# Nine zeroings of the states by TensorE at the start, and another order of VectorE's and ScalarE's work in each step

**Trace summary.** One profiled execution on the slowest core, in us unless ns is written; L12 is line 12 of the kernel. 1 busy time (PEld: TensorE's weight loads), 2 busy tenths in 40 slices (PEclk: granted clock), 3 DMA queues, 4 the chain that ended last, 5 costly groups with the idle time before them and its releaser, 6 DMA issues.

```text
span 1200.7 us, 21458 instructions
## 1 busy us (share of the span) xinstructions
PE 1176.4 (98%) x7016; PEld 1027.6 (86%) x7016; DVE 911.1 (76%) x1859; ACT 679.3 (57%) x1466; POOL 579.5 (48%) x629
## 2 busy tenths in 40 slices
PE   6899999999999999999999999999999999999998
PEld 5788888888888888888888888888888888888886
DVE  8867877778877778777778777788777787777874
ACT  7655555654566555556555565555565555655553
POOL 2644455535444545455454545454554445553534
PEclk9999999999999999999999999999999999999999
DMA  5111110111101111101111001111011111011000
GB/s 195 36 44 54 44 54 18 44 52 48 48 20 51 44 52 44 52 17 52 44 52 44 33 37 44 52 44 52 17 52 44 52 44 45 25 44 52 26 35 36
DMA packets 29796, 55.39 MB, mean 46 GB/s; under 512 B 2384, under 2 KB 3024, under 8 KB 29776
## 3 DMA queue, kind: packets, MB, share of 16 engines
q1 hardware_dynamic: 28800, 54.53, 12.5%
q10 hardware_dynamic: 976, 0.60, 0.2%
HBM read 38.35 MB, written 16.78 MB: 46 GB/s over the span
## 4 chain that ended last, share of the span: by engine, by line
PE 72%; DVE 19%; issue 7%; ACT 1%; DVEq 0%; POOL 0%; POOLq 0%; ACTq 0%
PE f_ps L1222 43%; DVE mix L916 8%; PE y_ps L1222 8%; PE s_ps L1460 6%; PE a_ps L1222 4%; DVE act L916 3%; DVE g L1043 3%; PE x_ps L1399 2%; PE f_ps L1256 2%; PE b_ps L1429 2%; DVE xkT_lo L832 2%; DVE ypick L1005 1%; PE a_ps L1394 1%; PE b_ps L1366 1%; PE a_ps L1366 1%
## 5 line engine op out<-in xcount | busy, mean ns | idle before, releaser
L1005 DVE TENSOR_TENSOR ypick<-x_ps,pick 128x256 f32<-128x256 f32 x192 | 80.8, 421 | 210.9 <-PE x_ps L1399 210.8
L419 POOL TENSOR_TENSOR v_lo<-v,v_hi 128x512 fp32r<-128x512 f32 x64 | 82.6, 1291 | 200.7 <-ACT v_hi L528 200.7
L434 POOL TENSOR_TENSOR actT_lo<-act,actT_hi 128x512 fp32r<-128x512 f32 x64 | 92.1, 1440 | 171.5 <-ACT actT_hi L661 170.4
L528 ACT ACTIVATE turn<-a_ps 128x256 f32<-128x256 f32 x192 | 73.1, 381 | 173.7 <-PE a_ps L1394 173.7
L1222 PE MATMUL f_ps<-xkT_hi,wfk_lo 128*128 128x256 f32 x512 | 151.6, 296 | 0.0
L1222 PE MATMUL f_ps<-xkT_lo,wfk_hi 128*128 128x256 f32 x512 | 144.6, 283 | 0.0
L1222 PE MATMUL f_ps<-xkT_hi,wfk_hi 128*128 128x256 f32 x512 | 144.5, 282 | 0.0
L916 DVE SCALAR_TENSOR_TENSOR mix<-xt,rest_mu,mix 128x256 f32<-128x256 f32 x128 | 142.3, 1152 | 0.8 <-ACT mix L528 0.8
L440 POOL TENSOR_TENSOR o<-o,g 128x512 f32<-128x512 f32 x62 | 85.5, 1379 | 98.2 <-DVE o L1056 98.2
L1222 PE MATMUL f_ps<-wr_hi,xrT_lo 128*128 128x512 f32 x256 | 112.6, 440 | 0.0
L1222 PE MATMUL f_ps<-wv_hi,xnT_lo 128*128 128x512 f32 x256 | 108.2, 423 | 4.0 <-DVE g L1043 1.1
(11 more groups left out here) (206 smaller groups left out, 3454.8 us busy)
## 6 DMA issues: line engine op xcount, KB each, us to landing
x_in<-x SPq DMA_DIRECT2D x32, 512.0 KB, 3.3
x_res<-x SPq DMA_DIRECT2D x32, 512.0 KB, 4.1
out<-o SPq DMA_DIRECT2D x64, 256.0 KB, 2.0
stage<-Wv_t SPq DMA_DIRECT2D x2, 512.0 KB, 7.4
g<-Wfk_t SPq DMA_DIRECT2D x2, 512.0 KB, 10.8
x_res<-Wfv_t SPq DMA_DIRECT2D x2, 512.0 KB, 13.8
gate_r<-Wr_t SPq DMA_DIRECT2D x1, 512.0 KB, 11.7
o<-Wr_t SPq DMA_DIRECT2D x1, 512.0 KB, 12.6
```

The costliest lines, as they stand in the source:

```text
L419: nc.gpsimd.tensor_tensor(v[t.par][1][:, j], v32, v[t.par][0][:, j].bitcast(F32), ALU.subtract).then_inc(v_lo, 1)
L434: nc.gpsimd.tensor_tensor(actT[1][:, half], act32[:, half], actT[0][:, half].bitcast(F32), ALU.subtract).then_inc(act_lo, 1)
L528: return nc.scalar.activation(out_, in_, ACT.Copy, **kw)
L1005: V.tensor_tensor(ypick, x_ps[:, 0:C].unsqueeze(1).to_broadcast([P, 2, C]), pick[:, i - 1], ALU.mult).then_inc(picked, 1)
```

**Old kernel.**

| what | value |
|---|---|
| time, median of 3 | 1200.53 us (1199.99 to 1201.1) |
| the profiled execution | 1202.5 us, its span 1200.7 us |
| PE busy | 1176.4 us (98%) |
| DVE busy | 911.1 us (76%) |
| ACT busy | 679.3 us (57%) |
| POOL busy | 579.5 us (48%) |
| PE before the first zeroing of the states | 3.19 us idle |
| PE before the first eight transposes (start 9.27 us, 1.97 us long) | 4.86 us idle |
| PE before the first keys-and-queries matmul (start 14.28 us) | 1.33 us idle |

**Computes.**

```python
xn = _layernorm(x)
# recurrence on h = layernorm(xn) * gamma + beta; keys, queries (64), values (512) are linear in h
def step(W, qkv):
    q_t, k_t, v_t = qkv
    y_t = W q_t
    W = W - 0.01 * (W k_t - v_t) k_t^T
    return W, y_t
s = xn + ys
xr = mu_r * xn + (1 - mu_r) * xn_prev ; xk = mu_k * xn + (1 - mu_k) * xn_prev
g = silu(sigmoid(xr @ W_r.T) * (square(relu(xk @ W_k.T)) @ W_v.T))
out = x + s * g
```

**Modification.** In every step ScalarE squares the second half of the activation straight after the third turned block, where it stood behind the key part, the states' high part, the transposed rows' high part and the fourth turned block; the fourth turned block goes ahead of the states' high part, and the first tanh ahead of the rows' high part. VectorE takes the low part of the second state behind the fifth pick, and the second gated product ahead of the second half of the gate's mix. TensorE zeroes both states seven times where it did once, and twice more ahead of the first tile's step.

```diff
--- before.py
+++ after.py
@@ -705,25 +705,23 @@
                 if main:
                     relu(t, 1)
                     turned_blocks(t, 3)
+                    squared(t, 1)
                 if nxt:
                     key_part(n)
+                if main:
+                    turned_blocks(t, 4)
                 if prev:
                     s_high(p, 1)
+                if main:
+                    tanh_r(t, 0)
                 if nxt:
                     xn_high(n)
-                if main:
-                    turned_blocks(t, 4)
-                    squared(t, 1)
-                if nxt:
                     key_high(n, 0)
                 if main:
-                    tanh_r(t, 0)
                     turned_blocks(t, 5)
-                if main:
                     tanh_r(t, 1)
                 if nxt:
                     key_high(n, 1)
-                if nxt:
                     gate_part(n)
                 if main:
                     turned_blocks(t, 6)
@@ -1117,12 +1115,13 @@
                 if main:
                     pick_factors(t, 4)
                 if prev:
-                    s_low(p, 1)
                     y_added(p, 1)
                 if nxt:
                     key_mix(n, 0)
                 if main:
                     pick_factors(t, 5)
+                if prev:
+                    s_low(p, 1)
                 if nxt:
                     key_mix(n, 1)
                 if main:
@@ -1134,9 +1133,10 @@
                 if nxt:
                     key_low(n, 1)
                     gate_mix(n, 0)
+                if main:
+                    gated_mix(t, 1)
+                if nxt:
                     gate_mix(n, 1)
-                if main:
-                    gated_mix(t, 1)
 
             first = Tile(0, 0)
             block_masks()
@@ -1628,13 +1628,18 @@
                 kv_half(t, 1, 0)
                 kv_half(t, 1, 1)
 
+            def zero_states(times):
+                for _ in range(times):
+                    for i in range(2):
+                        nc.tensor.matmul(s_ps[i], s_hi[i][:, 0:P], s_hi[i], start=True, stop=False,
+                                         skip_group_check=True)
+
             pe.wait_ge(dve_zero, 1)
-            for i in range(2):
-                nc.tensor.matmul(s_ps[i], s_hi[i][:, 0:P], s_hi[i], start=True, stop=False,
-                                 skip_group_check=True)
+            zero_states(7)
             for j in range(J):
                 xn_transposes(Tile(0, 0), j)
             bias_through_beta(0)
+            zero_states(2)
             first_step(Tile(0, 0))
             for t in range(1, FIRST):
                 step(Tile(0, t))
```

More of the change, by code:

```diff
@@ L1136, in step @@
                     gate_mix(n, 0)
-                    gate_mix(n, 1)
                 if main:
                     gated_mix(t, 1)
+                if nxt:
+                    gate_mix(n, 1)
             first = Tile(0, 0)
```

**Predicted.** TensorE, busy for 98% of the span, was taken to bound the kernel. 1200.5 less 8.4 (loop) and 1 (start) gave 1191.1, taken as 1192 us since the loop's gain may not be whole; 8 times in 10 between 1186 and 1200.5.

**Effect.** Slower: a run takes 0.83% more time than it did.

The changed kernel takes 1210.39 us (median of four, 1209.86 to 1211.03) against 1200.32 us: a ratio of 1.0083, 95% interval 1.0066 to 1.0101. It is 10.1 us slower, where 8.3 us faster was forecast. The profiled execution took 1209.89 us with a span of 1208.1 us; the one of before took 1202.5 us with 1200.7 us, so these two traces differ by 7.4 us. The traced execution of the kernel before was 2.2 us slower than its median, and that of the changed kernel 0.5 us faster than its own.

The account below looks back on a forecast made before the run.

Parts of the forecast that it names:

- 8.4 us from the loop: Loop, turn from tile to tile: removing TensorE's 0.28 us wait in each of 30 steps gains 8.4 us.
- 1 us from the start: Kernel start: 16 added matmuls raise TensorE's clock before the rows come; about 1 us gained, perhaps 1 us in all.
- The step that failed: Loop, VectorE's mix: earlier squaring takes GpSimd's low activation part out of its 3.67 us stretch; tile's end some 0.4 us earlier.
- The wait for the gated product: Values' first matmul: could start at 644.36, starts at 644.64 after VectorE's second product g; 0.28 us per step.
- its other side: Transposes of kq: copy delayed 0.6 us, each step loses 0.1 to 0.2 us, about 1204 us; slower by over 0.2%: 0.10.

**Why the prediction was wrong.**

The forecast was 1192 us (1186 to 1200.5), 8.4 us from the loop and 1 us from the start. Measured was 1210.39 us against 1200.32 us.

**The main cause of the loss.** In every step the first matmuls of the recurrence's sixth level on TensorE (the sixth couple) wait 0.58 us for VectorE's sixth pick (642.26 us where 641.68 was possible), and the transpose behind them loses 0.11 us more. The pick comes late because the two VectorE instructions straight ahead of it, which mix the second half of the feed-forward keys' input (mix), take 3.77 us together, where each takes 0.48 us when nothing disturbs it. The first begins 0.16 us after GpSimd has begun the low part of the next tile's transposed rows (xnT_lo, 2.21 us) and lasts until that ends; the second lasts until GpSimd's product of output and gate (o, 1.48 us) ends. Two moves of the change brought this about together: ScalarE's new order starts xnT_lo just as mix is due, and the low part of the second state, 0.6 us of VectorE, now stands ahead of mix and pushes it behind that start. With the state's low part moved from before those pieces to behind the sixth pick, the kernel takes 1190.42 us and a step 36.24 us, instead of 1210.39 and 36.92 us. With the state's low part left where the change put it and the second chunk's output on GpSimd cut to 8 of its 512 columns (the others are left out), it takes 1190.82 us. So it is not the 0.6 us of the state's low part as such, but the GpSimd instruction that mix is thereby pushed onto.

The Trainium skill, page "SBUF — State Buffer", section "Who interferes with whom", says that a VectorE instruction with two SBUF inputs contends with a GpSimd instruction that reads SBUF, and that the later to issue is blocked fully until the other ends. By that rule the traces agree: mix reads two tensors in SBUF and took 2.33 us beside xnT_lo, while the sixth pick, with one of its two inputs in PSUM, took 0.41 us beside a GpSimd instruction too.

**The step that failed** is the one that said that squaring earlier takes GpSimd's low part of the activation (actT_lo, 1.30 us) out of the stretch of mix, so that VectorE reaches the tile's end 0.4 us earlier and makes up for the later copy of the keys and queries (kq). actT_lo did leave the stretch, but mix took 3.77 us where it had taken 3.67, and the sixth pick came 4.63 us behind the fifth instead of 3.93. The wait at the transposes of kq was not quite made up either: 0.14 us of it came in each step. The forecast looked only at the instruction that left and not at what mix meets instead, and it never placed the state's low part, which the change puts straight ahead of mix. ScalarE's new order starts xnT_lo just as mix is due; the 0.6 us of the state's low part then decides whether mix gets in before xnT_lo (pieces of 0.87 us together, with the call moved away) or behind it. The loss needs both: with ScalarE's order put back and all else as changed, a step takes 36.57 us, the same as before, because mix then meets actT_lo first and ends with xnT_lo, as it did. The new order of ScalarE with the state's low part in its old place was not run.

**The wait for the gated product.** The forecast said that the values' first matmul waits 0.28 us in each step for VectorE's second gated product, and that the new order takes this away. The wait was there and did go: that matmul follows the pair into x_ps by 0.14 us where it was 0.51, so it was 0.37 us. The 0.28 came of counting 0.23 us for the pair, behind which the next matmul in fact starts after 0.14. As a gain by itself it was wrong. With only the gated product moved ahead, the kernel took 1202.51 us beside 1201.16, ratio 1.0003 (0.9993 to 1.0013) over all runs, and a wait of 5.8 us in 30 places stood at the transposes of kq, behind ScalarE's copy; by the starts of the matmuls it is 0.35 us a step. That is the mechanism the prediction named as its other side, with a loss of 0.1 to 0.2 us per step; here it cancelled the gain and cost nothing more. Where ScalarE's new order is in the kernel, the wait at the transposes of kq is 0.14 us and not 0.35. With the state's low part out of the way a step is 0.33 us shorter than before, and 30 steps make 9.9 us, near the 8.4 us forecast. That nearness is in part luck: the 0.33 is 0.37 won at the values, 0.14 lost at the transposes of kq, and 0.10 won at a place that the forecast did not name, the first matmul with actT_lo. It had stood 0.12 us behind the fifth transpose, and with the earlier squaring it stands 0.02 to 0.03 us behind it.

**The start** was forecast at 1 us; the zeroings alone brought the second tile forward by 2.4 us in the trace, and the median by 1.1 us (ratio 0.9983, 0.9974 to 0.9993). The first eight transposes take 1.09 us instead of 1.97 and the matmuls of the first keys and queries follow each other by 0.12 us instead of 0.21. Read from this spacing (256 columns in 0.21 us are 1.2 columns per ns, and 0.12 us is the spacing in the loop), they ran at the clock level of 2.4 GHz instead of 1.2. The fourteen zeroings themselves last 0.80 us at the longest and 0.39 us, as in the loop, at the shortest. The Trainium skill, page "TensorE: Matmul & The Clock Gate", section "Part 1: The HAM clock gate (the "warmup" mystery)", says that the throttled state is the default and that activity releases it; the spacing agrees, since only matmuls without use were added. The mechanism was as forecast, its size larger.

**The sum.** Loop -8.4 forecast, +10.6 in the traces; start -1 forecast, -3.3 in the trace of the changed kernel. The traces differ by 7.4 us and the medians by 10.1 us, since the traced execution of the kernel before was 2.2 us above its median, and the zeroings alone gained 0.8 to 3.1 us over all runs. The direction was lost in the loop: in each step 0.69 us lost at the sixth couple and 0.14 at the transposes of kq, against 0.37 and 0.10 won. The strongest contrary case named was the later copy of kq, with 1204 us; the wait for the sixth pick was not named at all.

**What to carry to other kernels.**

When a reordering moves an instruction of VectorE with two SBUF inputs, lay it beside GpSimd's queue and ask in the middle of which GpSimd instruction it will begin: here it ended within 0.3 us of the end of that one, and a second such instruction within 0.3 us of the end of the next. A call of 0.6 us that is put ahead of it can cost nothing or the length of a whole GpSimd instruction, according to where that boundary falls. Take a wait away only after following the queue of the engine that inherits the delay, since a gain at one bank can stand again as a wait one hand-over later.

**What the runs showed of the hardware.**

A piece of mix of 0.48 us lasted 2.33 us when it began 0.16 us after a GpSimd instruction of 2.21 us. When both pieces began before that instruction, they took 0.87 us together and the GpSimd instruction took 2.50 us. In the changed kernel two such pieces in a row are each held by one GpSimd instruction (2.33 and 1.52 us). The rows fit this order: after the first GpSimd instruction ends, one piece is let through and the next GpSimd instruction is ahead of the second piece. The time of being held counts as busy: VectorE's busy share says nothing of it, the longest duration of a group does.

The profile gives a granted clock of 1.00 for the stretch from 14.2 to 17.4 us of the kernel before, though its matmuls of 256 columns start 0.21 us apart there and 0.12 us apart in the changed kernel. At the start of this kernel the level is read from the spacing of the matmuls; the figure for the granted clock does not show it.
